# Turned queries of three head pairs made by GpSimd copies across partitions instead of a second projection

### What does this kernel compute?

```python
q  = layer_norm(latents) @ Wq            # 8 heads of 64, scaled by 64 ** -0.5
k  = rope(layer_norm(context) @ Wk)      # context keys are rotated
# rope(k) = k * cos + concat(-k[32:], k[:32]) * sin      per head
kl = layer_norm(latents) @ Wk            # latent keys are not
sim  = concat(q @ k.T, q @ kl.T)         # 256 + 256 columns
attn = softmax(sim);  out = (attn @ v) @ Wo
x = x + tanh(g) * out;  x = x + tanh(g2) * moe(layernorm(x))
```

### Which lines change?

The second (turned) query product is kept for pair one alone. For the other pairs only the plain query is projected and scaled; GpSimd then makes the turned one from it with four copies of 32 partitions x 128, each from the neighbouring block of 32 partitions and with changed sign. The scores of these pairs wait for the copies. The half-swapped weights of pairs two to four are no longer made. ScalarE scales the second query ahead of its tanh instead of behind the first exponential, and the third ahead of the second exponential; the third query product waits until the second is scaled, since both lie in one PSUM bank.

```diff
             def project_queries(p):
-                pe.wait_ge(turned_ok, p + 1)
-                for v, w in enumerate((QUERY, TURNED)):
+                if p == 0:
+                    pe.wait_ge(turned_ok, 1)
+                else:
+                    pe.wait_ge(ld_qk[p], 16)
+                if p == 2:
+                    pe.wait_ge(q_ok[1], 1)
+                for v, w in enumerate((QUERY, TURNED) if p == 0 else (QUERY,)):
                     last = T.matmul(query_banks[p][:, tile(v)], qk[p][:, w, :], keys_t[:, tile(OWN)], start=True, stop=True)
                 last.then_inc(q_mm, 1)

             def scores(p):
                 pe.wait_ge(q_ok[p], 1)
+                if p:
+                    pe.wait_ge(q_turned_ok, 4 * p)
...
             def query_scale(p):
-                act.wait_ge(q_mm, 3 if p == 1 else p + 1)
-                A.activation(queries[:, p], query_banks[p].rearrange("p (v q) -> p v q", v=2), ACT.Copy, scale=SCALE).then_inc(q_ok[p], 1)
+                n = 1 if p else 2
+                act.wait_ge(q_mm, p + 1)
+                A.activation(queries[:, p, 0:n], query_banks[p][:, tile(0, n)].rearrange("p (v q) -> p v q", v=n), ACT.Copy, scale=SCALE).then_inc(q_ok[p], 1)
...
+            query_scale(1)
             A.activation(tanh_gates[:], gates, ACT.Tanh).then_inc(gates_ok, 1)
             softmax_exp(0)
-            query_scale(1)
+            query_scale(2)
             softmax_exp(1)
             act.wait_ge(keys_tok_tr, 1)
             A.activation(keys_hi[:], u_bank[:].rearrange("p (k d) -> p k d", k=KT), ACT.Copy).then_inc(keys_hi_ok, 1)
-            query_scale(2)
             turned_probs(0)
...
             def query_scale(p):
                 dve.wait_ge(q_mm, p + 1)
-                V.tensor_scalar(queries[:, p], query_banks[p].rearrange("p (v q) -> p v q", v=2), SCALE, None, ALU.mult).then_inc(q_ok[p], 1)
+                V.tensor_scalar(queries[:, p, 0], query_banks[p][:, 0:P], SCALE, None, ALU.mult).then_inc(q_ok[p], 1)
...
-            def swap_query(p):
-                pool.wait_ge(ld_qk[p], 16)
-                G.tensor_scalar(by_halves(qk[p][:, TURNED]), by_halves(qk[p][:, QUERY])[:, :, ::-1, :], -1.0, None, ALU.mult).then_inc(turned_ok, 1)
+            def turn_queries(p):
+                pool.wait_ge(q_ok[p], 1)
+                for block in range(4):
+                    own, other = (slice(b * HEAD_DIM // 2, (b + 1) * HEAD_DIM // 2) for b in (block, block ^ 1))
+                    G.tensor_scalar(queries[own, p, 1, :], queries[other, p, 0, :], -1.0, None, ALU.mult).then_inc(q_turned_ok, 1)
...
-            swap_query(0)
-            swap_query(1)
+            pool.wait_ge(ld_qk[0], 16)
+            G.tensor_scalar(by_halves(qk[0][:, TURNED]), by_halves(qk[0][:, QUERY])[:, :, ::-1, :], -1.0, None, ALU.mult).then_inc(turned_ok, 1)
             pool.wait_ge(ctx_t_ok, QT)
             pool.wait_ge(lat_t_ok, QT)
             G.tensor_copy(keys_t_parts[0][:], keys_t[:]).then_inc(keys_t_hi_ok, 1)
-            swap_query(2)
             pool.wait_ge(keys_t_hi_ok, 1)
             G.tensor_tensor(keys_t_parts[1][:], keys_t[:], keys_t_parts[0][:], ALU.subtract).then_inc(keys_t_lo_ok, 1)
             split_weights(2)
-            swap_query(3)
+            pool.wait_ge(wk_lo_ok, 1)
+            turn_queries(1)
+            pool.wait_ge(q_turned_ok, 4)
             split_weights(3)
+            pool.wait_ge(wk_lo_ok, 2)
+            turn_queries(2)
+            turn_queries(3)
+            pool.wait_ge(q_turned_ok, 12)
```

More of the change, by code:

```diff
@@ L169, in flamingo_kernel @@
         turned_ok = sem("turned_ok")
+        q_turned_ok = sem("q_turned_ok")
         ident_ok = sem("ident_ok")
@@ L803, in by_halves @@
                 return w.rearrange("p (h t c) -> p h t c", h=2, t=2)
-            def swap_query(p):
-                pool.wait_ge(ld_qk[p], 16)
-                G.tensor_scalar(by_halves(qk[p][:, TURNED]), by_halves(qk[p][:, QUERY])[:, :, ::-1, :], -1.0, None, ALU.mult).then_inc(turned_ok, 1)
+            def turn_queries(p):
[3 more added lines that the diff above has]
+                    G.tensor_scalar(queries[own, p, 1, :], queries[other, p, 0, :], -1.0, None, ALU.mult).then_inc(q_turned_ok, 1)
             def split_weights(p):
                 hi, lo = (w[:, p - SPLIT, :] for w in wk_parts)
+                pool.wait_ge(ld_qk[p], 16)
                 G.tensor_copy(hi, qk[p][:, KEY, :]).then_inc(wk_hi_ok, 1)
```

### What does the profiler show before the change?

One profiled execution on the slowest core, in us unless ns is written; L12 is line 12 of the kernel. 1 busy time (PEld: TensorE's weight loads), 2 busy tenths in 40 slices (PEclk: granted clock), 3 DMA queues, 4 the chain that ended last, 5 costly groups with the idle time before them and its releaser, 6 DMA issues.

```text
span 51.9 us, 1074 instructions; the slowest of 8 cores (50.9 to 51.9 us)
## 1 busy us (share of the span) xinstructions
PE 47.4 (91%) x374; PEld 42.4 (82%) x374; DVE 31.7 (61%) x100; ACT 28.6 (55%) x81; POOL 10.4 (20%) x21
## 2 busy tenths in 40 slices
PE   1999969999799999999899999999999999999900
PEld 1777848987688989889799998879999999999900
DVE  0069454146989976799565944883998873205420
ACT  3703321960993499699878423020099999558000
POOL 4100014999400000000000000000000049980000
DMA  0292899979999999994000000000000000000001
GB/s 0 101 139 9 124 312 423 300 278 316 369 325 357 309 328 376 341 300 164 16 6 0 0 19 0 0 0 0 0 0 0 0 0 0 0 0 0 13 0 51
DMA packets 2741, 6.46 MB, mean 124 GB/s; under 512 B 432, under 2 KB 1328, under 8 KB 2736
## 3 DMA queue, kind: packets, MB, share of 16 engines
q1 hardware_dynamic: 2736, 6.39, 39.6%
HBM read 6.32 MB, written 0.07 MB: 123 GB/s over the span
## 4 chain that ended last, share of the span: by engine, by line
PE 70%; DVE 11%; DMA 10%; SPq 2%; issue 1%
DMA qk<-in_qk 10%; PE sim L381 8%; DVE neg_max L584 7%; PE trp L381 7%; PE trp L328 5%; PE l_bank L395 5%; PE k_bank L395 5%; PE sim L316 4%; PE y_bank L395 3%; PE sim L320 3%; PE sim L318 2%; DVE pt_lo L594 2%; PE trp L304 2%; PE y_bank L362 2%; PE u_bank L269 2%; PE u_bank L267 2%
## 5 line engine op out<-in xcount | busy, mean ns | idle before, releaser
L831 POOL TENSOR_TENSOR b_parts<-b,r_w 128x1024 f32<-128x1024 f32 x1 | 1.9, 1897 | 28.6 <-DVE r_w L777 28.6
L367 PE MATMUL sim<-warm 128*128 128x256 bf16 x30 | 6.5, 390 | 1.0 <-POOL warm L797 1.0
L499 ACT ACTIVATE probs<-sim,neg_max 128x512 f32<-128x512 f32 x6 | 4.1, 686 | 3.7 <-DVE neg_max L584 3.7
L594 DVE TENSOR_TENSOR pt_lo<-trp,pt_hi 128x512 fp32r<-128x512 f32 x8 | 5.4, 685 | 1.1 <-ACT pt_hi L504 1.0
L367 PEld LDWEIGHTS sim<-warm 128*128 128x128 bf16 x30 | 4.1, 139 | 2.4 <-POOL warm L797 1.0
L518 ACT ACTIVATE hidden<-up_scaled,small 128x128 f32<-128x128 f32 x12 | 3.7, 388 | 3.2 <-DVE up_scaled L715 3.2
L584 DVE TENSOR_REDUCE neg_max<-sim 128x1 f32<-128x512 f32 x6 | 3.9, 685 | 2.1 <-PE sim L320 2.0
L504 ACT ACTIVATE pt_hi<-trp 128x512 fp32r<-128x512 f32 x8 | 4.7, 596 | 0.4 <-PE trp L328 0.4
L328 PE MATMUL trp<-ident,probs 128*128 128x128 f32 x32 | 4.7, 275 | 0.2 <-DVE pt_lo L594 0.2
L328 PEld LDWEIGHTS trp<-ident,probs 128*128 128x128 f32 x32 | 3.6, 141 | 0.7 <-issue 0.7
L518 ACT ACTIVATE hidden<-trp,small 128x128 f32<-128x128 f32 x12 | 3.4, 364 | 1.3 <-PE k_bank L395 0.6
(11 more groups left out here) (179 smaller groups left out, 118.1 us busy)
## 6 DMA issues: line engine op xcount, KB each, us to landing
w<-in_w SPq DMA_DIRECT2D x8, 512.0 KB, 11.6
qk<-in_qk SPq DMA_DIRECT2D x4, 128.0 KB, 5.6
wvo_raw<-in_wvo SPq DMA_DIRECT2D x1, 512.0 KB, 6.2
b<-in_b SPq DMA_DIRECT2D x1, 512.0 KB, 16.5
tokens<-in_tokens SPq DMA_DIRECT2D x2, 128.0 KB, 2.3
rope<-in_rope SPq DMA_DIRECT2D x1, 256.0 KB, 5.8
out_x<-y_acc SPq DMA_DIRECT2D x1, 64.0 KB, 1.7
small<-in_small SPq DMA_DIRECT2D x1, 31.0 KB, 4.1
```

The source lines that it names most:

```text
L367: T.matmul(sim[0][:, tile(0, 2)].rearrange("p (t q) -> p t q", q=P), warm[:], warm[:].rearrange("p (t q) -> p t q", t=1).broadcast_to([P, ...
L499: A.activation(probs[:, h % 4, :], score_banks[h][:], ACT.Exp, bias=neg_max[:, h:h + 1], accum_out=sums[:, h:h + 1]).then_inc(exp_ok, 1)
L594: V.tensor_tensor(pt_lo[:, h // 2, :, h % 2, :], trp[h % 2][:].rearrange("p (k q) -> p k q", k=KT), pt_hi[:, h // 2, :, h % 2, :], ALU.sub ...
```

### What were the times without the change?

| | us |
|---|---|
| time, median of 3 runs | 53.55 (53.3 to 53.66) |
| the profiled execution's own time | 53.62 |
| its span on the slowest core | 51.9 (all cores 50.9 to 51.9) |
| TensorE busy | 47.4 (91%) |
| VectorE busy | 31.7 (61%) |
| ScalarE busy | 28.6 (55%) |
| GpSimd busy | 10.4 (20%) |

### What happened to the run time?

The kernel now needs 1.1% less time.

| | before | after |
|---|---|---|
| time, median of 20 runs each | 53.35 us | 52.87 us |
| ratio (95% interval) | | 0.9887 (0.9855 to 0.9919) |
| the profiled execution's own time | 53.62 us | 53.19 us |
| its span on the slowest core | 51.9 us | 51.5 us |
| spans of the eight cores | 50.9 to 51.9 us | 49.8 to 51.5 us |

The ratio leaves disturbed runs out. It stands for 0.60 us (0.43 to 0.77) of 53.35 us; the plain medians in the table differ by 0.48 us. The forecast was 0.44 us.

A forecast was written before the change was run, and what follows sets the result against it. TensorE was taken to run almost without a gap between 8 and 21 us and to lead. Of 0.66 us of its work removed, 2 x 0.22 = 0.44 us lies on the path: 53.55 - 0.44 = 53.1 us, range 52.75 to 53.7.

The forecast's parts named there:

- two of the three query products: On TensorE's chain, pairs two's and four's products each drop from about 0.45 to 0.22 us and count in full, 0.44 us.
- pair three's product would bring nothing: On TensorE ahead of its wait for VectorE's latent keys: the 0.22 us taken away only lengthens that wait.
- the GpSimd copies, which make the turned queries instead, hide: On GpSimd: pair two's copies end near 13 us, needed about 14.9; the last near 18, wanted about 19 and 20.5.
- The estimate of their price (0.5 us): On GpSimd: each of the twelve 32x128 copies takes 0.5 us; a negated 128x128 swap took 0.53 us.
- The strongest way to the other side: On GpSimd: copies across partitions cost about 1.0 us each, fourth scores wait some 3 us, kernel takes about 56 us.
- the sum, 53.55 - 2 x 0.22 = 53.1 us: Whole kernel: 53.55 us less 0.44 us for pairs two's and four's products on TensorE's path gives the likeliest time.
- Within 1%: Whole kernel: time changes by no more than 1%, chance 0.5; faster by over 1% had 0.37, slower 0.13.

### Why was the prediction right in kind and short in size?

- **That the kernel gets faster by two of the three query products** held, and is the main cause of the measured outcome: TensorE makes the queries of pairs two and four once instead of twice, on the path, and each of the two fell from 0.45 or 0.44 us to 0.22 us. On cores whose weights come early, the stretch from TensorE's product of pair one's latent keys to the last accumulate fell from 40.69 to 40.25 us, by the forecast 0.44 us. With only pairs two and four changed, five of eight cores showed that same 40.25 us.
- **That pair three's product would bring nothing**, since TensorE then waits for VectorE's latent keys, held: with pair three alone changed the stretch stayed at 40.69 us, and the wait grew from 0.3 to 0.5 us. That the first comparison's 0.60 us lies close to 0.66 us, the three products together, is a coincidence.
- **That the GpSimd copies, which make the turned queries instead, hide** held: without them the stretch was the same 40.25 us. The estimate of their price (0.5 us) was good, 0.52 us of busy time each and about 0.6 us from one to the next, so the last ended at 19.08 us and not near 18 us, 1.5 us ahead of its scores. The strongest way to the other side, copies at 1.0 us each, did not come true, but too many copies do cost: with pair two's copies made twice the kernel took 54.44 us, 1.49 us more than with them made once, and the one run in which every core kept its full clock 0.95 us more.
- **The step that failed is the sum, 53.55 - 2 x 0.22 = 53.1 us: its starting term was too high, and 2 x 0.22 us is not what every core saves.** The first comparison puts the changed kernel at 0.9887 of 53.35 us, which is 52.75 us, 0.36 us below the forecast (53.11 us before rounding). 0.20 us of that is the start: 53.55 us was a median of three runs, and twenty gave 53.35 us. The other 0.16 us is the saving, 0.60 us where 0.44 us was forecast. That 0.44 us was read on the slowest core alone, where pair two's weights come early. On cores where they land after TensorE is ready for them, the 0.53 us swap of these weights stood between the landing and the second product. There the change saves 0.62 us (40.12 to 39.50 us from pair two's first key product to the last accumulate), and with the swap alone left out of the kernel before, the late cores fell to 39.91 and 39.92 us. But the late cores do not account for the 0.16 us: two of the eight of the kernel before were late, which by an estimate adds 0.05 us to the mean over cores (0.18 us times 2/8), and in none of the eight traced executions, of all kernels, was the slowest core a late one.
- **Where the 0.16 us comes from stays open, and it lies within the scatter.** The interval of the first comparison, 0.43 to 0.77 us, holds 0.44 us. Timed again, the change gave a ratio of 0.9917 (0.9869 to 0.9965), 0.44 us, and over 78 runs in which no core's mean granted clock was below 0.99 the mean span of the cores fell by 0.41 us (standard error 0.04). "Within 1%" had been given the larger chance, and the first ratio is 1.1% faster; the two timings do not settle on which side of 1% the change lies, and 0.41 to 0.44 us is 0.8%.

### What carries over to other kernels?

Work taken from the leading engine pays only up to the next wait for another engine: mark that wait in the chain first, and count only what lies outside its reach. Read the chain on all cores, because which transfer lands last differs between them, and with it what is on the path and how much slack a helper engine has. Differences under one per cent are better read as a stretch of the trace that starts behind the first transfers, which repeated within 0.04 us here, than as a ratio of times, which had an interval of 0.3 to 0.9% of the time on either side.

### What did the runs show of the hardware?

- **A GpSimd operation that reads one block of 32 partitions and writes another is priced like one over all 128.** The 32x128 negated copies took 0.517 to 0.528 us, the 128x128 negated swap of the kernel before 0.53 us; a 128x128 cast took only 0.29 us. The Trainium skill ("GPSIMD Engine Reference", section 4.1, Engine selection) calls GpSimd roughly line-rate for one input. At this size the traces agree for the cast and differ for the negated copies: VectorE scaled a 128x128 query from PSUM in 0.28 us, as long as GpSimd's cast and about half as long as its negated copy.
- **VectorE was not slowed by twelve copies beside it.** Its step that takes the low part of the transposed probabilities (pt_lo, 128x512) took 0.68 us at 16.09 us before, with GpSimd idle, and 0.68 us at 15.76 us after, in the middle of the copies. The Trainium skill ("GPSIMD Engine Reference", section 8, Key points) states that the two share their SBUF interfaces and contend where VectorE runs in a two-port mode or has two SBUF inputs. The trace agrees as far as it goes: pt_lo takes one of its inputs from PSUM, and no step with two large SBUF inputs ran beside the copies.
- **A wait of 1.3 us was followed by a slower clock on one core and not on another.** With pair two's copies doubled, core 5 idled for 1.26 us with a clock of 1.00 before and during the wait. Over the next 4.1 us its clock was 0.58 on average, and 0.50, the 1.2 GHz level, from 15.5 to 17.5 us; then it was back at 1.00. Core 4 idled for 1.27 us and kept its clock. The Trainium skill ("TensorE: Matmul & The Clock Gate", section "HAM oscillation — how this bites in real kernels") describes longer waits, for DMA, that re-throttle TensorE so that the next work starts at the lower clock. What core 5 shows has the same shape, and core 4 shows that it need not happen. That the wait brought the clock down is not shown; three of this kernel's four runs had a core with a mean clock of 0.965 to 0.968, and one of the 32 runs with the copies made once.
